# A recommendation tower on one core: both cross layers of all sixteen pairs in two parts of 512 columns, with layer 1's rows spread in PSUM

### Which function is being tuned?

```python
e = jnp.stack([tbl_f[ids[:, f]] for f in range(32)], axis=1)      # 1024 x 32 fields x 16
x0, xk, outs = e, e, []
for W in (W0, W1, W2):                                            # three cross layers, 64 units each
    xk = relu(einsum('bmd,bhd,mhk->bkd', x0, xk, W))
    outs.append(sum(xk, axis=2))                                  # reduced over the 16 values
h = concatenate([z, dense_ctx], axis=1)                           # z: 3 * 64, dense: 16
h = maximum(h @ W_top1 + b_top1, 0)                               # 208 -> 512
h = maximum(h @ W_top2 + b_top2, 0)                               # 512 -> 256
y = h @ W_top3                                                    # 256 -> 1
```

### What does the change do?

Every pair now passes layer 1 and layer 2 in two parts of 512 columns, one pair after the other, and layer 1 of a pair no longer runs ahead. The rows of layer 1 are spread into PSUM by TensorE for every pair, ahead of the last four contractions of the pair before; `yrep1` and its DMAs are gone. The rows of layer 2 are replicated half by half, one half of the transfers issued by ScalarE, the other by SyncE, and a pair's `xrep` is loaded after the replicated rows of the pair before have arrived. The tower's matmuls stand among layer 1's contractions. The last pair's final product is no longer split.

```diff
-HALVED = 3
-SPREAD = 3
 WARM_UP, WARM_ON = 24, 8
-ROUNDS = (PAIRS - 8) // SLOTS
+ROUNDS = (PAIRS - 4) // SLOTS
...
         def first1(p):
 
-            return 16 * p if isinstance(p, int) and p <= HALVED else 16 * p - 8
+            return 16 * p
 
         def first2(p):
-            return 16 * p + 8 if isinstance(p, int) and (p < HALVED or p == PAIRS - 1) else 16 * p + 16
+            return 16 * p + TS
...
+        def replicate(engine, dst, src, arrived, s, c):
+
+            src = src[:]
+            pitch = src.ap[0][0]
+            width = 2 * CCOLS
+            for g in range(2):
+                to = HALF * c + width * g
+                engine.dma_start(dst[:, s, to:to + width],
+                                 bass.AP(src.tensor, src.offset + (UNITS * g + 32 * s) * pitch + width * c,
+                                         [[pitch, 32], [0, 4], [1, width]])).then_inc(arrived, 16)
...
+            def half_rows2(p, par, c):
+
+                sp.wait_ge(relued[1] if c else relued1_half, p + 1)
+                if not (isinstance(p, int) and p < 2):
+                    sp.wait_ge(prod_ready, first2(p - 2) + TS)
+                sp.nop(nofuse=True)
+                replicate(sp, yrep2[par], y[1], yrep2_half[c], 1, c)
+
+            def during(i, n):
 
                 p, _, _, par, _ = pair(i, n)
                 _, slot1, quarter1, _, _ = pair(i, n + 1)
                 _, slot2, quarter2, _, _ = pair(i, n + 2)
-                before = first2(p - 1)
-                load_xrep(slot1, quarter1, 1 - par,
-                          (lambda t: before + TS // 2 + t // 2 + 1) if halved else (lambda t: before + t + 1))
-                store_x(slot2, quarter2)
+                for c in range(2):
+                    half_rows2(p, par, c)
+                sp.wait_ge(yrep2_half[1], REPLICATED * (p + 1))
+                sp.nop(nofuse=True)
+                load_xrep(slot1, quarter1, 1 - par, first2(p - 1) + TS)
+                for c in range(2):
+                    store_half(slot2, quarter2, c)
...
-            load_first(0, xrep_first)
-            load_first(1, xrep_in[0])
-            store_x(1, 0, True)
-            load_xrep(1, 0, 1)
-            store_x(2, 0, True)
-            for n in range(1, 1 + HALVED):
-                load_during(0, n, True)
+            for c in range(2):
+                store_half(0, 0, c)
+                load_half(0, c)
+            for c in range(2):
+                store_half(1, 0, c)
+                half_rows2(0, 0, c)
+
+            sp.wait_ge(yrep2_half[1], REPLICATED)
+            for c in range(2):
+                load_half(1, c)
+            store_half(2, 0, 0)
+            half_rows2(1, 1, 0)
+            store_half(2, 0, 1)
+            half_rows2(1, 1, 1)
+            sp.wait_ge(yrep2_half[1], REPLICATED * 2)
+            load_xrep(2, 0, 0, first2(0) + TS)
+            for c in range(2):
+                store_half(3, 0, c)
...
+                replicate(act, yrep2[par], y[1], yrep2_half[c], 0, c)
...
+            def both_layers(i, n, group=None):
+                p, _, _, par, _ = pair(i, n)
+                if group is not None:
+                    rectify_h1(group)
+                half_relu1(p, par, 0)
+                if group is not None:
+                    rectify_h2(group)
+                    keep_score(group)
+                half_relu1(p, par, 1)
+                squares_of(i, n + 1)
+                relu0(p + 1)
                 relu2(p)
...
-            def half_layer1(p, c, between):
-                dve.wait_ge(spread_done, p + 2 if p else c + 1)
+            def half_layer1(i, n, c, between):
...
+                dve.wait_ge(spread_done, c + 1 if isinstance(p, int) and p == 0 else p + 2)
...
             def both_layers(i, n):
                 p = pair(i, n)[0]
-                layer2(i, n - 1, {3: ((0, p + 1),), 6: ((1, p),)})
-                layer1(i, n + 1, {4: ((2, p - 1),)})
-
+                first = isinstance(p, int) and p == 0
+                half_layer1(i, n, 0, {} if first else {1: ((0, p),)})
+                half_layer1(i, n, 1, {1: ((0, p),)} if first else {0: ((2, p - 1),)})
+                half_layer2(i, n, 0, {2: ((1, p),)})
+                half_layer2(i, n, 1, {})
+
...
-            half_sums(0, 0)
-            warm_up(WARM_ON)
-            half_layer0(0, 0)
+            first_sums(0)
+            warm_up(WARM_ON // 2)
+            first_layer0(0)
             half_spread(0)
             pe.wait_ge(w12_in, 32)
             half_layer1(0, 0, 0)
-            half_sums(0, 1)
+            first_sums(1)
             half_layer1(0, 0, 1)
-            half_layer0(0, 1)
+            first_layer0(1)
+            half_spread(1)
             half_layer1(0, 0, 2)
-            half_spread(1)
             half_layer1(0, 0, 3)
-            for u in range(TS // 2):
-                half_layer1(0, 1, u)
-            half_sums(1, 0)
-            half_layer2(0, 0, 0)
-            half_layer2(0, 0, 1)
-            half_layer0(1, 0)
-            half_layer2(0, 0, 2)
-            half_layer2(0, 0, 3)
-            half_layer2(0, 1, 0)
-            half_sums(1, 1)
-            half_layer2(0, 1, 1)
-            half_layer2(0, 1, 2)
-            half_layer0(1, 1)
-            spread(1)
-            half_layer2(0, 1, 3)
-            for p in range(1, HALVED):
-                for c in range(2):
+
+            def both_layers(i, n, group=None, some=range(2)):
+                p = pair(i, n)[0]
+                for c in some:
                     for u in range(TS // 2):
                         half_layer1(p, c, u)
-                pair_sums(0, p + 1, 0)
+                        if group is not None:
+                            if c == 0 and u == 1:
+                                hidden1(group)
+                            if c == 1 and u == 1:
+                                hidden2(group)
+                            if c == 1 and u == 2:
+                                scores(group)
+                if isinstance(p, int) and p == PAIRS - 1:
+                    for c in range(2):
+                        for u in range(TS // 2):
+                            half_layer2(p, c, u)
+                            if c == 1 and u == 1:
+                                last_z01()
+                    return
+                pair_sums(i, n + 1, 0)
                 half_layer2(p, 0, 0)
                 half_layer2(p, 0, 1)
-                pair_sums(0, p + 1, 1)
+                pair_sums(i, n + 1, 1)
                 half_layer2(p, 0, 2)
-                layer0(0, p + 1, 0)
-                layer0(0, p + 1, 1)
+                for k in range(2):
+                    layer0(i, n + 1, k)
                 half_layer2(p, 0, 3)
                 for k in range(2, SUMS + 1):
-                    layer0(0, p + 1, k)
-                half_layer2(p, 1, 0)
-                if p + 1 < SPREAD:
-                    spread(p + 1)
-                for u in range(1, TS // 2):
+                    layer0(i, n + 1, k)
+                spread(p + 1)
+                for u in range(TS // 2):
                     half_layer2(p, 1, u)
-            layer1(0, HALVED, {0: (0,), 1: (1,)}, {2: (0, 1), 3: (2, 3, 4)})
-            sums_at = {0: (0,), 2: (1,)}
-            layer0_at = {2: (0,), 3: (1,), 4: (2,), 5: (3,), 6: (4,)}
+
+            both_layers(0, 0, None, (1,))
             pe.wait_ge(mlp_in, 16 * 6)
-
-            def both_layers(i, n):
-                layer1(i, n, sums_at, layer0_at)
-                layer2(pair(i, n - 1)[0], 2 * i + (n - 4) // 2 if n % 2 == 0 else None)
-
+            for n in (1, 2):
+                both_layers(0, n)
             with pe.Fori(0, ROUNDS) as i:
-                for n in range(4, 4 + SLOTS):
-                    both_layers(i, n)
-            for n in range(4, 7):
-                both_layers(ROUNDS, n)
-            last = PAIRS - 1
-            layer1(ROUNDS, 7, {}, {})
-            layer2(last - 1, OLAST - 1)
-            pe.wait_ge(relued[2], last)
-            for t in range(TS):
-                contract(first2(last), t, w2_sb, acc[2], halves=(t == TS - 1))
-                if t == 5:
-                    last_z01()
+                for n in range(3, 3 + SLOTS):
+                    both_layers(i, n, 2 * i + (n - 3) // 2 if n % 2 == 1 else None)
+            both_layers(ROUNDS, 3, OLAST - 1)
             mlp_last()
```

More of the change, by code:

```diff
@@ L95, in rows @@
         def rows(p, c):
-            at = 2 + 2 * c if p == 0 else 4 + 2 * c
+            at = 2 + 2 * c if isinstance(p, int) and p == 0 else 4 + 2 * c
             return banks[:, at:at + SS, :]
@@ L212, in _ @@
         def _(sp):
[L213 to L221, removed]
@@ new lines, in _ @@
+            for c in range(2):
[8 more added lines that the diff above has]
+                store_half(3, 0, c)
+            during(0, 2)
+            load_features(0)
+            with sp.Fori(0, ROUNDS - 1) as i:
+                for n in range(3, 3 + SLOTS):
+                    during(i, n)
```

(157 more changed lines are left out.)

127 lines of the change are left out of this document (35 added, 92 removed).

### What did one profiled run look like?

One profiled execution on the slowest core, in us unless ns is written; L12 is line 12 of the kernel. 1 busy time (PEld: TensorE's weight loads), 2 busy tenths in 40 slices (PEclk: granted clock), 3 DMA queues, 4 the chain that ended last, 5 costly groups with the idle time before them and its releaser, 6 DMA issues.

```text
span 675.2 us, 9853 instructions
## 1 busy us (share of the span) xinstructions
PE 626.6 (93%) x3838; PEld 267.0 (40%) x3840; DVE 597.3 (88%) x315; ACT 118.0 (17%) x254; POOL 427.4 (63%) x262
## 2 busy tenths in 40 slices
PE   7786989995979999999999999999999999999997
PEld 3454545553323433343334333343334333342424
DVE  1576599993869999999999999999999999999992
ACT  0201102020221120213021120213020220210101
POOL 6778878788888888888888888888881000000000
PEclk9899899999899999999999999999999999999998
DMA  5658365429052909373573819283664719091200
GB/s 185 180 144 275 108 196 176 143 57 316 12 129 50 336 16 292 97 252 137 144 250 91 297 34 299 63 277 111 177 218 120 263 60 316 13 321 59 63 12 1
DMA packets 59732, 106.20 MB, mean 157 GB/s; under 512 B 15921, under 2 KB 28065, under 8 KB 59698
## 3 DMA queue, kind: packets, MB, share of 16 engines
q1 hardware_dynamic: 31298, 70.86, 29.3%
q10 hardware_dynamic: 20208, 32.75, 17.2%
q0 software_dynamic: 8192, 2.11, 3.4%
HBM read 72.42 MB, written 2.10 MB: 110 GB/s over the span
## 4 chain that ended last, share of the span: by engine, by line
PE 54%; DVE 17%; issue 9%; ACTq 8%; DMA 6%; ACT 3%; POOL 2%; SPq 1%; DVEq 0%
PE banks L742 32%; DVE prod L499 11%; ACTq L326 8%; PE banks L640 7%; PE banks L715 5%; DVE prod L510 5%; PE banks L621 4%; DMA yrep<-y 4%; POOL emb L206 2%; PE banks L761 2%; PE banks L650 2%; DVE zt L533 1%; DMA xrep<-x_scratch 1%; ACT squares L339 1%; ACT h L418 1%
## 5 line engine op out<-in xcount | busy, mean ns | idle before, releaser
L499 DVE TENSOR_TENSOR prod<-xrep,yrep 128x2048 f32<-128x2048 f32 x207 | 460.4, 2283 | 17.3 <-DMA yrep<-y 13.3
L206 POOL DMA_INDIRECT emb<-in_table,rows_sb x256 | 426.4, 1666 | 77.8 <-issue 77.6
L742 PE MATMUL banks<-prod,w_sb 128*64 128x512 f32 x1664 | 382.5, 600 | 17.2 <-DVE prod L499 16.4
L742 PEld LDWEIGHTS banks<-prod,w_sb 128*64 128x64 f32 x1664 | 115.2, 138 | 245.3 <-issue 211.0
L715 PE MATMUL banks<-prod,w_sb 128*64 128x256 f32 x768 | 93.0, 390 | 13.4 <-DVE prod L510 12.4
L715 PEld LDWEIGHTS banks<-prod,w_sb 128*64 128x64 f32 x768 | 54.5, 139 | 48.8 <-DVE prod L510 16.1
L510 DVE TENSOR_TENSOR prod<-xrep,banks 128x2048 f32<-128x2048 f32 x24 | 53.4, 2280 | 22.1 <-PE banks L690 22.1
L339 ACT ACTIVATE squares<-banks 128x512 f32<-128x512 f32 x112 | 57.8, 601 | 67.3 <-PE banks L621 67.3
L640 PE MATMUL banks<-squares,w_sb 128*64 128x512 f32 (+1 forms) x288 | 64.8, 550 | 2.5 <-ACT squares L350 2.5
L510 DVE TENSOR_TENSOR prod<-xrep,yrep 128x2048 f32<-128x2048 f32 x24 | 53.6, 2282 | 6.7 <-DMA yrep<-y 6.7
L533 DVE TENSOR_REDUCE zt<-y 128x32 f32<-128x512 f32 (+1 forms) x48 | 32.5, 678 | 13.8 <-ACT y L412 8.0
(11 more groups left out here) (45 smaller groups left out, 102.5 us busy)
## 6 DMA issues: line engine op xcount, KB each, us to landing
xrep<-x_scratch SPq DMA_DIRECT2D x120, 512.0 KB, 6.9
yrep<-y ACTq DMA_DIRECT2D x104, 256.0 KB, 7.7
emb<-in_table,rows_sb POOLq DMA_INDIRECT x256
xrep<-x_scratch SPq DMA_DIRECT2D x16, 256.0 KB, 4.5
yrep<-y ACTq DMA_DIRECT2D x24, 128.0 KB
x_scratch<-emb SPq DMA_DIRECT2D x52, 32.0 KB
w_sb<-in_w ACTq DMA_DIRECT2D x2, 512.0 KB, 5.5
feat<-zt SPq DMA_DIRECT2D x46, 16.0 KB
```

The source lines that it names most:

```text
L206: nc.gpsimd.indirect_dma_start(emb[slot][:, j * DIM:j * DIM + DIM], None, table, bass.IndirectOffsetOnAxis(ap=rows_sb[:, JS * p + j:JS * p ...
L499: nc.vector.tensor_tensor(prod[t % RING][:], xr[:, t:t + 1, :].to_broadcast([P, SS, COLS]), yr[:], ALU.mult).then_inc(prod_ready, 1)
L742: mm = nc.tensor.matmul(to[UNITS * c:UNITS * c + UNITS, :], w[:, t, s, :], prod[t % RING][:, s, HALF * c:HALF * c + HALF], start=(t == 0 a ...
```

### What were the times without the change?

| | before |
|---|---|
| time, median of 3 | 676.59 us |
| the profiled execution: its time, its span | 676.97 us, 675.2 us |
| TensorE matmul busy | 626.6 us (93%) |
| VectorE busy | 597.3 us (88%) |
| ScalarE busy | 118.0 us (17%) |
| GpSimd busy | 427.4 us (63%) |
| DMA moved | 106.20 MB, mean 157 GB/s |
| chain that ended last | TensorE 54%, VectorE 17%, issue 9%, ScalarE's queue 8%, DMA 6% |

### What happened to the run time?

The kernel now needs 2.0% more time.

The changed kernel takes 689.75 us (median of four runs, 689.31 to 692.53), the kernel before 676.96 us on the same chip: the ratio is 1.0199, 95% interval 1.0167 to 1.0231, so 13 us slower. The profiled execution spans 687.4 us in place of 675.2.

What follows compares the result with a forecast made beforehand. The prediction took VectorE to bound the kernel before, nearly balanced with TensorE, and TensorE to bound later pairs after. Its terms, -24 + 37 - 9 = +4 us, gave 681 us, range 668 to 693.

Steps and rivals of the forecast that it cites:

- VectorE sets the pace before, 74.8 us for two pairs: Middle of the kernel before: VectorE bounds a pair with a tower plus one without, 74.8 us, TensorE close behind.
- The start, -24 us, pair 1 at 66 and pair 3 at 143: Kernel start: pair 1's products come at about 66 instead of 79.4 us, pair 3's at 143 instead of 167.3.
- TensorE becomes the limit, about 38 and 43.0 us, 81.1 together: Later pairs: TensorE bounds them, about 38 us without a tower, 43.0 with one; two take 6.2 us more than before.
- Six couples lose 37 us: Later pairs, taken as six couples of two at 81.1 us each: 37 us lost in all.
- The last pair and the drain, -9 us, as layer 1 of the last pair no longer trails: Kernel end: about 9 us gained, layer 1 no longer trailing behind another pair's layer 2 and its sums.
- The way to the other side, 79 us for two pairs and 668 us in all: Later pairs: tower matmuls fit TensorE's waits for products, couples lose only 25 us; no own chance, faster overall 0.27.

### Why the change made the kernel slower, and where the prediction was right and wrong

The main cause: the change took away the slack that TensorE had, and TensorE became the limit. Before, layer 1 ran a pair ahead and VectorE set the pace; a couple (a pair with a tower, that is the small matrix layers of 128 rows, and a pair without one) took 75.12 us, of which VectorE's own work was 74.0. After, TensorE's queue sets the pace and a couple takes 81.25 us in most places (83.35 where the loop turns). Over six couples that is 41.1 us lost. Won were 23.6 us up to pair 3's first product, and 6.4 us right behind it, where the kernel before lost time to a relu (3.06) and to replicated rows (4.29) at its change of order. The last pair and the drain took 1.1 us more: +12.2 us of span, +13 us of time.

The gain at the start is read from the traces: the wait of 6.9 us for pair 1's spread rows is 1.7 us after the change, and those of 6.7 and 9.0 us for replicated rows are gone. No run takes that part of the change alone.

The loss of 6.1 us in a couple has two parts:

- *The tower is no longer hidden.* After, a pair with a tower takes 42.57 us and one without 38.68: 3.9 us of a tower's 4.5 are exposed, where the kernel before paid 1.1. With 20 of a tower's 36 matmuls left out the changed kernel gained 15.1 us and the kernel before, whose couples then took VectorE's own 74.02 us, only 6.0. This is 2.8 us of the 6.1.
- *The handover from pair to pair.* Also without a tower a pair takes 38.68 us, 1.7 more than VectorE's 37.0. TensorE stands still for the relu (0.70) and spreads for 1.47 us with all four product tiles full, so VectorE waits 1.61 us. This is 3.4 us of the 6.1. With the spread moved behind one contraction the kernel took 679.57 us, 10.2 less; the wait fell from 1.61 to 0.82 us, not to zero, as VectorE then waited for the spread rows themselves. So half of this part is shown to be the order of TensorE's queue; that the other half is the spread is read from the trace.

What it is not: with layer 2's products freed of their wait for the replicated rows (16.5 us in the trace) the kernel took 689.41 us, no less, and the waits moved to TensorE; only in the last pair were these rows worth 2.0 us. Nor the fine contractions: six contractions take 10.51 us from start to start with matmuls of 256 columns and 10.45 with 512. Nor the clock: TensorE's mean granted clock was 0.985 before and 0.998 after.

Step by step:

- *"VectorE sets the pace before, 74.8 us for two pairs."* Right; the average is 75.12, which makes the loss 2 us smaller over six couples.
- *The start, -24 us, pair 1 at 66 and pair 3 at 143.* Right: 66.28 and 143.74, -23.6 us.
- *TensorE becomes the limit, about 38 and 43.0 us, 81.1 together.* Right in the mechanism and nearly in the sum (38.68 and 42.57, 81.25), with errors that offset each other. The 36.5 us between spread and relu are measured again after the change (184.34 to 220.90). But the spread was put at 0.71 us, from a row that held half of its matmuls at the edge of a window; whole, it is 16 matmuls and 1.47 us:
```profile
116.77 1.54 PE L690 MATMUL banks<-y,spread_sb 32*128 32x256 f32 x16
```
  (this is the kernel before, the same spread). So the pair without a tower was 0.7 us too short, and the pair with one, estimated at 43.0, 0.4 too long. The contraction was put at 1.77 us by dividing a merged row, whose length holds the modelled drain of its last matmul once; from start to start six of them take 10.51 us, 1.75 each (this doesn't enter the sum). The Trainium skill, Perfetto Trace Analysis, section "Summary: the profiler window per engine type", says that a TensorE slice runs to an estimated end; the trace agrees, as the rows of contractions overlap the start of the next row by 0.07 to 0.17 us.
- *Six couples lose 37 us.* Mis-sized: 41.1. The prediction left out the turns of TensorE's loop, 2.1 us each and two of them, which nothing covers once TensorE sets the pace. The other differences (the 2 us of the first step, and 81.25 for 81.1 us) nearly cancel.
- *The last pair and the drain, -9 us, as layer 1 of the last pair no longer trails.* Wrong, and the largest error: from the start of the last sixteen products to the end it is 50.75 us before and 51.83 after, +1.1. After the change VectorE waits 2.0 us for replicated rows in it; with layer 2's products freed of these waits the stretch took 49.8 us. So the better order of the last pair gave about 1 us and the waits took it back; why it gave no more is open.
- *The way to the other side, 79 us for two pairs and 668 us in all.* It didn't happen: the tower found no waits to hide in.

The sum said +4 us, the span grew by 12.2 and the time by 13, to 689.75 us, within the range of 668 to 693. Of the 8 us between sum and span, 10.1 are the last pair and the drain, 4.1 the couples (the loop turns) and 0.4 the start, less 6.4 that were won right behind the start and that the prediction didn't name. That these 6.4 made up for most of the wrong term is luck.

### What carries over to other kernels?

Count the work of the second busiest engine in its own order before you take away the run-ahead that hides it: here it had room for most of a tower in two pairs and no more, and the new order asked for spread, standstill and turns on top, and so exposed what had been put into its gaps. An instruction that waits for another engine's result should stand behind work that is ready; one contraction moved ahead of the spread was worth 10 us. And size an instruction from start to start of whole groups, not from the length of a merged row or one cut by a window.

### What did the runs show of the hardware?

TensorE loses 1.9 us at each turn of its loop in the changed kernel, waiting for nothing that the profile shows; its timeline at the first turn:
```profile
304.27 7.13 PE L633 MATMUL banks<-prod,w_sb 128*64 128x256 f32 x64
...
313.27 3.67 PE L633 MATMUL banks<-prod,w_sb 128*64 128x256 f32 x32 [1.88 <-issue]
```
With the loop written out the gap is gone, and it is also gone with the loop kept and half as many contraction matmuls in it. Three more kernels with a long body (the spread moved, the wait for replicated rows taken out, 20 matmuls less in each tower) have it at both turns, 1.5 to 1.8 us. That points neither to the branch alone nor to the length of the stream alone, but to a jump back in a long body: four pairs make 1384 matmuls (328 a pair and 72 for two towers) and as many weight loads in the one, 872 and as many in the other. The packets of instructions that queue 8 moved fell from 49 (0.80 MB) to 44 with the loop written out, and to 33 with half the matmuls.

The Trainium skill, Advanced Engine Details and Errata, section "ISA Cache", gives TensorE a cache of 128 KB for instructions, in lines of 256 instructions. By that figure, as an estimate, 2768 instructions (177 KB at 64 bytes, the size that the Trainium skill, Perfetto Trace Analysis, gives in "The 4-stage abstract model") don't fit and 1744 (112 KB) do. The two runs agree with that; a body just under and just over the size wasn't tried.
